# One block for three stages, and values moved beside scores, in a two-layer attention and feed-forward kernel

**Trace summary.** One profiled execution on the slowest core, in us unless ns is written; L12 is line 12 of the kernel. 1 busy time (PEld: TensorE's weight loads), 2 busy tenths in 40 slices (PEclk: granted clock), 3 DMA queues, 4 the chain that ended last, 5 costly groups with the idle time before them and its releaser, 6 DMA issues.

```text
span 1320.0 us, 44086 instructions
## 1 busy us (share of the span) xinstructions
PE 1254.1 (95%) x17244; PEld 1111.5 (84%) x17245; DVE 992.0 (75%) x2446; ACT 796.2 (60%) x1552; POOL 525.0 (40%) x557
## 2 busy tenths in 40 slices
PE   6899999985999999989899999999999999999987
PEld 5788888875999999977788888888888888888867
DVE  4888888875655555538788788888877887788884
ACT  4566677733655555556666766666666666666653
POOL 2466666662212212157444424433453345243100
PEclk9899999987999999989999999999999999999999
DMA  3124423204222222130110111011011101110000
GB/s 108 66 82 143 139 88 96 78 37 148 80 73 79 74 77 77 58 89 24 30 34 14 34 34 35 14 31 38 14 34 30 38 11 34 35 34 18 2 10 18
DMA packets 86536, 71.21 MB, mean 54 GB/s; under 512 B 25088, under 2 KB 73216, under 8 KB 86368
## 3 DMA queue, kind: packets, MB, share of 16 engines
q1 hardware_dynamic: 74768, 42.71, 11.2%
q0 software_dynamic: 11600, 26.10, 6.5%
HBM read 40.73 MB, written 28.05 MB: 52 GB/s over the span
## 4 chain that ended last, share of the span: by engine, by line
PE 51%; DVE 2%; ACT 1%; issue 1%; POOL 1%; DMA 0%; DVEq 0%; ACTq 0%; POOLq 0%
PE c_ps_w L83 23%; PE c_ps_w L1708 9%; PE c_ps_s L1674 5%; PE c_ps_w L1697 5%; PE c_ps_w L1725 4%; PE c_ps_w L1683 4%; PE c_ps_w L1576 1%; DVE c_shifted L2134 1%; DVE c_r_max L2133 0%; DVE c_shifted L2128 0%; DMA c_back<-sorted_y,k_y_row_of 0%; ACT c_shifted L1920 0%; PE c_ps_w L1620 0%; DVE c_r_sum L2143 0%; POOL k_X L1467 0%
## 5 line engine op out<-in xcount | busy, mean ns | idle before, releaser
L1457 POOL DMA_INDIRECT c_back<-sorted_y,k_y_row_of x112 | 117.0, 1045 | 113.7 <-PE c_ps_w L1697 64.3
L1483 POOL TENSOR_TENSOR c_rstd<-c_var,c_minus_half 128x1 f32<-128x1 f32 x64 | 35.4, 553 | 313.5 <-DVE c_var L2111 313.2
L92 POOL DMA_INDIRECT sorted_x<-a_xn,f_slot_of x128 | 128.1, 1001 | 78.3 <-PE a_ps_w L909 36.2
L1708 PEld LDWEIGHTS c_ps_w<-c_wo,c_o_t 128*128 128x128 f32 x1024 | 122.6, 193 | 22.2 <-issue 10.9
L1200 PE MATMUL d_ps_y<-e_w_all,d_h_t 128*128 x1136 | 138.5, 275 | 0.0
L1708 PE MATMUL c_ps_w<-c_wo,c_o_t 128*128 128x128 f32 x1024 | 128.5, 279 | 9.1 <-ACT c_o_t L1915 8.9
L1071 POOL DMA_DIRECT2D sorted_y<-d_y_rows x71 | 51.0, 718 | 208.2 <-DVE d_y_rows L1102 204.0
L1200 PEld LDWEIGHTS d_ps_y<-e_w_all,d_h_t 128*128 128x128 f32 x1136 | 133.4, 192 | 0.0
L1887 ACT ACTIVATE c_q_t<-c_ps_w 128x512 f32<-128x512 f32 x120 | 70.4, 603 | 80.7 <-PE c_ps_w L83 79.6
L2128 DVE TENSOR_TENSOR c_shifted<-c_ps_s,c_mask 128x1024 f32<-128x1024 f32 x64 | 78.3, 1224 | 49.4 <-PE c_ps_s L1674 48.7
L1149 ACT ACTIVATE d_h_t<-d_ps_h,d_biases 128x256 f32<-128x256 f32 x284 | 112.2, 478 | 2.5 <-PE d_ps_h L83 2.0
(11 more groups left out here) (265 smaller groups left out, 3594.7 us busy)
## 6 DMA issues: line engine op xcount, KB each, us to landing
d_x_rows<-sorted_x SPq DMA_DIRECT2D x71, 128.0 KB, 2.1
sorted_y<-d_y_rows POOLq DMA_DIRECT2D x71, 128.0 KB, 2.2
k_X<-in_x SPq DMA_DIRECT2D x16, 256.0 KB, 3.0
a_q_rows<-in_ctx SPq DMA_DIRECT2D x16, 256.0 KB, 3.4
ctx_cols<-a_q_t SPq DMA_DIRECT2D x16, 256.0 KB, 2.3
k_ctx_raw<-ctx_cols SPq DMA_DIRECT2D x16, 256.0 KB, 2.8
out<-k_X SPq DMA_DIRECT2D x15, 256.0 KB, 3.4
sorted_x<-a_xn,f_slot_of POOLq DMA_INDIRECT x128
```

The costliest lines, as they stand in the source:

```text
L92: pool.indirect_dma_start(out=sorted_x, out_offset=bass.IndirectOffsetOnAxis(ap=slot_of[:, choice, t:t + 1], axis=0), in_=xn2[:, k, :], in ...
L1457: pool.indirect_dma_start(out=(back_1 if g == 1 else back)[:, choice, k, :], out_offset=None, in_=sorted_y, in_offset=bass.IndirectOffsetO ...
L1708: last = pe.matmul(w[:, 0:D], o_t[:, j, :], wo[:, j, :], start=(j == 0), stop=(j == J - 1))
```

**Starting point.**

| what | us |
|---|---|
| timed runs: 1331.47, 1334.38, 1335.37; median | 1334.38 |
| the profiled execution's own time | 1321.62 |
| its span in the profile | 1320.0 |
| PE busy | 1254.1 (95%) |
| DVE busy | 992.0 (75%) |
| ACT busy | 796.2 (60%) |
| POOL busy | 525.0 (40%) |

**Computes.**

```
x = x + cross_attention_0(layernorm(x), ctx)     # one 64x64 map per batch, both directions, a linear layer
x = x + mixture_of_experts(layernorm(x))         # 8 experts, the best two for each row, and a shared expert
q, k, v = layernorm(x) @ wq, ctx @ wk, ctx @ wv  # 16 heads of width 64
x = x + softmax(q k^T / 8) v @ wo                # for each batch and head a 64x64 map
x = x + relu(layernorm(x) @ w1 + b1) @ w2 + b2   # width 512
```

**Modification.**

- All three stages share one `nc.Block()`, and all semaphores live for the whole kernel. In place of the block's end, stage A's five engines each add one to `first_done` when they have waited for their own last results, and SP, DVE, ACT and PE of stage D wait for five. At the end of stage D, DVE adds one to `experts_done`, for which POOL and ACT wait at the start of stage C; TensorE goes on without a wait.
- Stage A: `up(c, 0)` moves ahead of the transposes `at`, `bcol`, `up(c, 1)` and `up(c, 2)` stand behind them, and `up(c, 3)` after the attention. In the drain's turn that still has a group b, POOL runs `root2(b)` ahead of that turn's scatters of group c.
- Stage D: `ps_y` takes the first two PSUM banks. DVE starts with two `copy_w1`, then `low_x(0, 0)`, then the third.
- Stage C: in slot p `values(p - 2)` runs right behind `scores(p)`, and `out_projection(p - 2)` two or three pieces of work later; `transpose_probs(p - 1)` comes late in the slot. There are six value buffers in place of five. `x4_transposes` and all four `feed_up` are in slot k = 2 (were in k = 1 and 2), `xn_transposes` is the last of slot k = 3. Pair 2's values and output projection move from the prologue into slot 4. Slot 63 runs the values of pairs 61 and 62. ACT, DVE and POOL are reordered to fit.

```diff
-    BANKS, V_RING = 6, 5
+    BANKS, V_RING = 6, 6
...
+                if a is None and b is not None:
+                    root2(b)
                 if c is not None:
                     scatter(c, 0, 1)
...
-                if b is not None:
+                if a is not None and b is not None:
                     root2(b)
...
             for i in range(KEPT):
                 pool.wait_ge(scattered[i], 16 * 2 * NT // KEPT)
+            pool.sem_inc(first_done, 1)
...
+            sp.wait_ge(first_done, 5)
             for n in range(PEEL):
                 load(0, n)
...
-            for n in range(3):
-                copy_w1(0, n)
+            dve.wait_ge(first_done, 5)
+            copy_w1(0, 0)
+            copy_w1(0, 1)
             low_x(0, 0)
+            copy_w1(0, 2)
             low_x(0, 1)
...
+            dve.wait_ge(y_ready, N_SORTED)
+            dve.sem_inc(experts_done, 1)
...
+            pool.wait_ge(experts_done, 1)
             pool.memset(minus_half[:], -0.5).then_inc(half_set, 1)
...
             transpose_probs(2)
-            project_q(1, (4, 5))
-            values(2)
-            project_q(1, (6, 7))
-            out_projection(2)
+            project_q(1, (4, 5, 6, 7))
             project_v(GT + 3, range(2))
             xn_transposes(2)
...
                 scores(p)
+                values(p - 2)
+                if k == 2:
+                    x4_transposes(g - 1)
                 if k == 3:
                     feed_down(g - 1, 0)
                 if last:
+                    project_v(p, range(2))
+                    transpose_probs(p - 1)
+                    out_projection(p - 2)
+                    if k == 2:
+                        feed_up(g - 1, range(HC))
+                    if k == 3:
+                        feed_down(g - 1, 1)
+                        values(p - 1)
+                        last_transposes("x4a", 0)
+                        out_projection(p - 1)
+                    continue
+                if k == 0:
+                    project_q(g + 1, (0, 1, 2))
...
+                out_projection(p - 2)
+                if k == 0:
+                    project_q(g + 1, (3, 4))
...
+                transpose_probs(p - 1)
+                if k == 0:
+                    project_q(g + 1, (5, 6))
...
+                if early:
+                    project_v(p + GT, range(2))
+                if k == 2:
+                    feed_up(g - 1, range(HC))
+                if k == 3 and early:
+                    xn_transposes(g + 2)
...
                 shift(p)
-                normalise_x4(p - 2)
                 if k == 0 and g + 1 < G:
                     low_ctx(g + 1)
+                if k == 2:
+                    low_part("x4", g - 1)
                 if k == 3 and g + 2 < G:
                     normalise_x(g + 2)
                 if k == 3:
-                    for half in range(2):
-                        finish(g - 1, half)
+                    finish(g - 1, 0)
+                add_attention(p - 2)
                 normalise_probs(p)
...
-                add_attention(p - 1)
```

More of the change, by code:

```diff
@@ L1299, in filled @@
             yield from (("pt", 2, half) for half in range(2))
[L1300 to L1303, removed]
+            yield from (("q", 1, j) for j in (4, 5, 6, 7))
             yield from (("v", GT + 3, h) for h in range(2))
@@ L1320, in filled_in_slot @@
             coming, early, last = g + 1 < G, g + 2 < G, g + 1 == G
[L1321 to L1327, removed]
+            yield from (("pv", p - 2, b) for b in range(NB))
+            if k == 2:
+                yield ("x4", g - 1)
             if k == 3:
@@ L1330, in filled_in_slot @@
             if last:
[L1331 to L1338, removed]
-            if k == 2:
-                yield from (("up", g - 1, j) for j in (0, 1, 2))
+                yield from (("v", p, h) for h in range(2))
@@ new lines, in filled_in_slot @@
+                yield from (("pt", p - 1, half) for half in range(2))
+                yield ("o", p - 2)
+                if k == 2:
+                    yield from (("up", g - 1, j) for j in range(HC))
+                if k == 3:
+                    yield ("down", g - 1, 1)
+                    yield from (("pv", p - 1, b) for b in range(NB))
+                    yield ("x4a", g)
+                    yield ("o", p - 1)
+                return
+            if k == 0:
+                yield from (("q", g + 1, j) for j in (0, 1, 2))
@@ L1344, in filled_in_slot @@
-            if k == 0 and coming:
-                yield from (("q", g + 1, j) for j in (4, 5))
+            yield from (("pt", p - 1, half) for half in range(2))
+            if k == 0:
+                yield from (("q", g + 1, j) for j in (5, 6))
             if k == 1:
-                yield ("x4", g - 1)
-            if k == 1 and coming:
                 yield from (("k", g + 1, j) for j in (3, 4))
-            if k == 1 and early:
-                yield ("v", p + GT, 0)
+            if early:
+                yield from (("v", p + GT, h) for h in range(2))
@@ L1352, in filled_in_slot @@
             if k == 2:
[L1353 to L1358, removed]
-                yield ("xn", g + 2)
[L1360 to L1365, removed]
-                yield ("q", g + 1, 6)
@@ L1367, in filled_in_slot @@
-            if k == 0 and early:
-                yield from (("v", p + GT, h) for h in range(2))
-            if k in (1, 2) and early:
-                yield ("v", p + GT, 1)
+                yield from (("up", g - 1, j) for j in range(HC))
+            if k == 3 and early:
+                yield ("xn", g + 2)
         NUMBER = {name: n for n, name in enumerate(filled())}
@@ L2216, in _ @@
                     low_part("xn", g + 2)
-                if k == 3 and g + 1 == G:
-                    low_last("x4a", 0)
-                add_attention(p - 1)
+            low_last("x4a", 0)
+            add_attention(NT - 2)
             normalise_x4(NT - 2)
```

225 lines of the change are left out of this document (101 added, 124 removed).

**Predicted.** TensorE was taken to bound stage C, with DVE also close to full in stage A; terms summed to 26.55 us off the profiled 1321.62, giving 1295.1, or 1307.5 us as a timed run, range 1297 to 1322.

**Effect.** Run time went down by 1.5%.

The changed kernel took 1312.7 us (median of 4 runs, 1312.54 to 1314.41), the kernel before 1334.0 beside it: 0.9849 of the time, with an interval of 0.9837 to 0.9862. That is 21.3 us less. The forecast was 1307.5 in a range of 1297 to 1322, so the time lies in the range and 5 us above the forecast. The terms behind it came out less well than their sum, in both directions.

The account below looks back on a forecast made before the run.

Parts of the forecast that it names:

- the join: Stage C, scores and values run side by side: 0.30 us saved per slot, 1.2 per group, 14.4 over groups 2 to 13.
- the same matmuls: Stage C: what moves with the joined scores and values issues the same matmuls, so no gain or loss was counted.
- rival C: Stage C: slower, as 128 small matmuls in a row run TensorE out of instructions; up to 1391 us; chance 0.04.
- Groups 1 and 14: Stage C: waits for `low_part` and `c_o_t` go, besides the join's 1.2 each; gains of 2.9 and 2.65 us.
- The block's ends: After stage A 3.0 us gained, plus 0.5 for `low_x` ahead of the third copy; after stage D 1.7 us.
- the one priced there: Start of stage C: TensorE idles ahead of `first_transposes`; a repeat of its 4 us at half clock would cost half of them.
- root2 in the drain: Stage A's drain: POOL runs `root2` first, not behind its scatters, so DVE waits less; gain of 2.4 us.
- Group 15: End of stage C: DVE decides and the last slot's work is serial; loss of 1.0 us (loss 3.1 to gain 3).
- A: Stage C: a new wait for `low_part` ahead of `project_q` takes part of the gain; 1317 us at 0.7 per group; chance 0.22.
- B: Stage C: the seam saves nothing, as the two blocks drain all the same; 9.75 us left, 1324.5; chance 0.08.
- the hand-over from stage A to stage D: Last scatter to stage D's first product: 3.0 us gained at the block's end and 0.5 from `low_x`.
- The reorder of `up`: Stage A's turns: the same matmuls, costed at nothing, 1 us either way in the 13 turns said to have it.

Follow-up runs that it names:

- second profile: The kernel before, nothing edited, run once more with a new profile: 1335.0 us; the profile's span is 1333.1 us.
- first profile of before: The profile of the unedited kernel before that was read ahead of the prediction, of an execution of 1321.6 us, faster than every other run of that kernel.

**Why the prediction was right, and where it was wrong.**

*The mechanism of the join was right, its size low.* Forecast 0.30 a slot with bounds 0.27 and 0.33, measured 0.34. The terms are those of the prediction: one way in and one way out, 0.10 each, and what the first block no longer waits for at its end. That last one was read as 0.07; the values start 0.98 us behind the scores, not 1.09, so it is 0.11, with some 0.03 more in the second block, whose start to the next matmul is 1.06. A group gained 1.64, and 1.35 of it is the seam. The other 0.3 no run tests by itself, but the starts in PE's timeline show it, in the step that I cost at "the same matmuls": the output projection. Before, second profile:

```profile
876.03 0.40 PE L83 MATMUL c_ps_w<-c_xn_t_high,k_wq_low 128*128 128x512 f32 x1
876.38 2.02 PE L1708 MATMUL c_ps_w<-c_wo,c_o_t 128*128 128x128 f32 x16
878.16 0.48 PE L83 MATMUL c_ps_w<-c_xn_t_high,k_wq_high 128*128 128x512 f32 x1
```

and in the changed kernel:

```profile
821.41 0.39 PE L84 MATMUL c_ps_w<-c_xn_t_high,k_wq_low 128*128 128x512 f32 x1
821.64 1.95 PE L1718 MATMUL c_ps_w<-c_wo,c_o_t 128*128 128x128 f32 x16
823.35 0.48 PE L84 MATMUL c_ps_w<-c_xn_t_high,k_wq_high 128*128 128x512 f32 x1
```

From the last matmul ahead of it to the first behind it the way takes 2.13 us before and 1.94 after; in another slot of the group it took 2.05. Together that is 0.3 a group. Before, the output projection stood close behind ACT's copy that it reads, which is the likely reason; PE has no idle time there, so such short waits hide inside "busy".

The Trainium skill's page "TensorEngine Tiling (Array Packing)", section "Key Properties", says that a change of the tiling mode, other than a change of tile, drains TensorE. The rows agree in that the seam between the two blocks, where the tiling stays the same, loses nothing, and they give the change a price here: 0.34 us for going out and in once more. That what is lost is a drain, no row shows. The rule of the Trainium skill's page "TensorE: Matmul & The Clock Gate" that spoke for rival C does not hold in these rows: 64 matmuls start in 0.98 us, 15 ns each, and the second block's 1.06 up to the next matmul is below the 1.09 of a separate block.

*Groups 1 and 14* came out within 0.6 us. The waits named there are gone.

*The block's ends* were right in kind. In the run with root2 put back, last scatter to stage D's first product is 322.76 - 314.88 = 7.88 us, against 10.62 before, 2.7 gained of 3.5 forecast. Of this 0.5 is `low_x`: transposes to first product take 1.58, before 2.10. The rest, 2.2, agrees with the 2.3 of the shared block alone, above. After stage D the gather follows the last store's issue by 3.35 us, before by 4.77; 1.42 of the 1.7 (568.07 + 0.68 is 568.75, not 568.9, so that the term should have been 1.9). Timelines of POOL, before:

```profile
573.35 0.71 POOL L1071 DMA_DIRECT2D sorted_y<-d_y_rows  x1 [1.08 <-DVE d_y_rows L1102]
...
578.12 1.05 POOL L1445 DMA_INDIRECT c_back<-sorted_y,k_y_row_of  x1 [0.68 <-issue]
```

and after:

```profile
577.86 0.71 POOL L1085 DMA_DIRECT2D sorted_y<-d_y_rows  x1 [1.08 <-DVE d_y_rows L1116]
...
581.21 1.04 POOL L1456 DMA_INDIRECT c_back<-sorted_y,k_y_row_of  x1 [0.68 <-issue]
```

Another 0.4 is given back on the way to scores(0). The likely reason is the one priced there: TensorE now idles 4.7 us ahead of the first transposes, and its granted clock then averages 0.77 from 592 to 598, between its levels of 1.2 and 2.4 GHz.

*The step that failed is root2 in the drain.* It is a term of the sum that came out with the other sign. The prediction costed it at a gain of 2.4 us, and said of the scatters behind it that they "have the rest of the drain to land". The last scatter did come 2.7 us earlier. But the eight scatters of group 14 now run until those of group 15 are ready, so POOL issues fifteen with only 0.3 us between, and in every profile where it does (five of the eleven kernels) ACT's gelu starts 13 to 14 us after its product and DVE stands for 7 to 9. In the other six, where a pause of about 2 us cuts the run, ACT loses 0.1 to 1.9 us and DVE at most 2.2. What came in place of the gain is a loss of 9.7 us of the whole: 1312.7 against 1303.0. Not all of it need be the stop's. The profile of the changed kernel is 12.0 us longer than that with all of stage A's order put back; 8.3 of this had come by stage D's first product (329.04 against 320.78), and 4.1 came from group 15 on, where TensorE's granted clock was lower (0.88 and 0.90 against 1.00 and 0.95). Whether the stop has a part in that is not shown. No rival had the stop. The prediction looked for new waits on TensorE in stage C, and asked of POOL's queue only who stands behind whom, not what its traffic does to the other engines.

*Group 15* lost 1.85 us in these two profiles, 1.0 forecast, but that agreement tells little, as the clock moves it by more. The same three slots in the kernel with all of stage A's order put back:

```profile
1238.19:1264.28 26.09, 22.63 (x491) 20.14 (x490) 23.70 (x39) 15.75 (x27) 2.69 (x4) 1.00 0.05 13
```

They take 26.09 us at a clock of 1.00, where the changed kernel's took 28.81 at 0.88, and the first profile of before 28.63 at 1.00. So at a full clock these slots gain 2.5 us, and the loss is behind them, in slot 63 and the end: 34.6 us, before 31.0, at 0.95 and 0.94.

The rivals A, B and C did not come: PE has no gap in 521.53 us, nothing waits for `c_xn_t_low` in a steady group, and the second block keeps the pace of the first.

So that the total came within 5 us is in part luck: the groups with the join gave 5.2 us more than their term, the hand-over from stage A to stage D came out 10.3 below its own, and the rest nearly balances. (The reorder of `up`, costed at nothing, stands in 14 turns, not 13; it is worth nothing.) Without the early root2 the changed kernel takes 1303.0, below the forecast.

Still open is why a run of scatters without a pause delays the other engines. That PE's results were made and reached ACT and DVE late is what the rows show; the path on which they were held up no view here shows. The second stop, 8 to 9.5 us for ACT in the prologue, appeared in four kernels' profiles that differ in stage A alone. No run took it apart, but POOL's timeline is alike: ACT and DVE wait there while POOL issues six gathers 0.3 us apart, and go on between 0.9 us ahead of the end of that run and 1.4 us behind it (608.69, 610.11 and 610.13 with the up products put back). The six gathers stand in every profile, so they alone do not decide. In the four the first of them is issued 0.5 to 0.7 us after scores(0) starts; in the others 1.0 to 1.7 us after, and there ACT waits 2.2 us, or 4.6 in the one with 1.0. Why that should matter is not shown.

**What to carry to other kernels.**

Put blocks that use the array in tiles of 64x64 side by side: each way out and in costs 0.34 us here, which a profile books as busy time, so look at starts, not at busy shares. An earlier start on the engine that issues the DMAs was not free here, as it let their issues run together; after such a change, look for waits of several engines that end together, shortly after a run of DMA issues has ended.

**What the runs showed that was not expected.**

Fifteen indirect scatters in a row, 1.26 us apart, went with a stop of ACT, DVE and SP: ACT went on at 314.89, 13.5 us after its product, where it follows by 0.1 us in five of the six kernels without such a run, and eight stores of SP took 15.35 us in place of 7.99. In all five profiles with it ACT went on 2.2 to 2.7 us after the last scatter's issue had ended. A single pause of 1.97 us in the run cut ACT's delay to 1.9 us. The stop does not need the stores or the shared block, and the early root2 alone does not bring it.
